# Another prologue for a two-block diffusion transformer: who issues the first loads, and what runs before the main loop

## The chip, the cores and the metric

The kernel runs on one core of one Trainium2 chip. The metric is the device time of one execution, in microseconds, all loads and stores included. The three runs shown for the kernel before gave 191.0 us as their median, from 189.62 to 192.38.

## The reference

Two DiT blocks stand one after the other, each with its own weights. The input `x` is 8 batches of 128 tokens of 144 channels, the condition 8 rows of 144. One block, cut to what matters:

```python
ada = silu(c) @ W_ada + b_ada                  # 8 x 864: six modulations of 144
shift1, scale1, gate1, shift2, scale2, gate2 = split(ada, 6)
h = layernorm(x) * (1 + scale1) + shift1
q, k, v = split(h @ W_qkv + b_qkv, 3)          # 16 heads of 9 channels
x = x + gate1 * (softmax(q @ k.T / 3) @ v @ W_proj + b_proj)
h = layernorm(x) * (1 + scale2) + shift2
x = x + gate2 * (gelu(h @ W_fc1 + b_fc1) @ W_fc2 + b_fc2)
```

## The kernel before

Everything stays in SBUF. One batch (128 tokens on 128 partitions) is the unit of attention, and four batches share one pass of the first MLP product. Each engine has its own hand-written program, and semaphores order them. In both layers a loop over slots `i` runs a software pipeline: slot `i` does the query and key products (`qkv`) of batch `i+2`, the transposes of K and Q of batch `i+1`, the scores of batch `i` (twice: `max_scores` for the row maximum, then `exp_scores` with the maximum folded into Q, after `transpose_q2`), and the values, projection and residual of batches `i-1` and `i-2`.

Fp32 operands that need more precision than the fast fp32r product gives are split: ACT writes a rounded high part (`high_part`, `high_weights`), and POOL or DVE subtracts it for a low part (`low_part`, `low_weights`, `low_qk`). A product then runs as several matmuls. `keep_warm` issues matmuls of 512 columns on zeros.

The prologue before the slots, in the order of the work:

- SP issues all loads (L279 to L297), each a `dma_start` at L220: half of `w_ada` of layer 0, then, after a memset of DVE (`cleared`), the condition `cT`, the rest of `w_ada`, its other half, batch 0 of `X`, the QKV weights `raw_q`, the constants (an identity and a row mask), the weights of layer 1's modulation, and batches 1 to 7 of `X`.
- ACT takes the exponential of the condition (L545), DVE completes the silu (L747 to L750, `silu_done`), ahead of which DVE clears whole tiles (L737 to L744); the tile `QK` is cleared after it (L752 to L756).
- PE runs ten warm matmuls (L1058), then the first three modulations of batch 0 on all partitions (L1063), then all modulations of all batches in four column groups (`ada_columns`, L986). ACT copies the first (L549) from PSUM into `MOD1`. For batch 1 PE broadcasts a row of `ada` (L1011) and ACT copies it (L509). For the other batches SP stores `ada` to DRAM (`store_ada`) and loads it back, broadcast over the partitions (`load_mod1`).
- DVE modulates batch 0 (`modulate_first`, L609 and L613). POOL makes its low part (`low_part`, L370 to L372), and modulates batches 1 and up itself (L358 to L365).
- DVE makes the low parts of the QKV weights (`low_weights_first`, L629 to L632).
- PE enters `slot(0, -2)`, `slot(0, -1)` and then the loop. `transpose_h` (L790) turns the modulated batch, ACT evacuates it (`evac_ht`, L432), `qkv` (L802) follows, ACT and DVE split the result (`split_qkv`, L443; `low_qk`, L639), `transpose_k` (L816) and `transpose_q` (L826) follow with DVE's and ACT's evacuations (`evac_kt`, L648; `evac_q1`, L451). `transpose_k` runs five warm matmuls ahead of the first three batches (L807). `first_scores` of batch 0 (L837) stands in slot 0, after batch 1 has been through the same steps. DVE reduces the scores (`neg_max`, L654), writes the maximum into Q (`split_max`, L662), and `transpose_q2` (L897) and `exp_scores` (L846) follow.

Of the kernel before, what the change touches and what calls it, by code (L numbers as in the profile page):

```python
# [5 lines left out]
def dit_two_blocks(nc, x, cond_t, w_ada, w_qkv, w_proj, w_fc1, w_fc2, marks, out):  # L6
# [41 lines left out]
    with ctx:  # L48
# [31 lines left out]
        mhalf = sb("mhalf", [P, 1])  # L80
        table = sb("table", [P, 1])
# [27 lines left out]
        ada_bank = [fc1_bank[0], b5]  # L109
        ada_dram = nc.dram_tensor("ada_scratch", (L, HP, ADA), F32, kind="Internal").ap()  # L110


        x_in = [sem("x_first_in"), sem("x_rest_in")]
# [8 lines left out]
        mod1_first = sem("mod1_first")  # L122
        mod1_first_mm = sem("mod1_first_mm")
# [85 lines left out]

        def transposes(i):  # L210

            return norms(i - 1) if i > FIRST else []
# [5 lines left out]
        def _(sp):  # L218
# [20 lines left out]
            def load_qkv(l):  # L239
                if l > 0:  # L240
                    sp.wait_ge(wq_ready, l)
                load_split(raw_q, w_qkv, l, 3 * C, raw_q_in)
# [20 lines left out]
            def load_mod1(l):  # L263
# [3 lines left out]
                for k, (b0, b1) in enumerate(((0, 2), (2, 4), (4, B))):  # L267
                    if l == 0 and k == 0:
                        continue
# [22 lines left out]
            load(X[:, 1:B, :], x[1:B, :, :].rearrange("b t c -> t b c"), x_in[1])  # L292
# [27 lines left out]
        def _(pool):  # L320
# [26 lines left out]

            def inv_std(q):
# [5 lines left out]
            def modulate(q, l, b):  # L354
# [5 lines left out]
                if l == 0 and b < 2:  # L360
                    pool.wait_ge(mod1_first, b + 1)
                else:
                    pool.wait_ge(mod1_in[min(b // 2, 2)], 16 * l if b < 2 else 16 * (l + 1))
# [30 lines left out]
            nc.gpsimd.memset(warm[:].bitcast(F32), 0.0).then_inc(warm_ready, 1)  # L394
# [5 lines left out]
            low_part(0)  # L400
            slot(0, FIRST + 1)
            pool.wait_ge(const_in, 16)
            for l in range(L):
                for i in range(-1 if l == 0 else 0, LAST + 1):
# [8 lines left out]
        def _(act):  # L413
            def high_weights(part, l, raw, w, n, arrived, hi):

                if part == 0:
                    act.wait_ge(arrived, 32 * (l + 1))
# [80 lines left out]
            def slot(l, i):  # L498
# [8 lines left out]
                if l == 0 and i == -2:  # L507
                    act.wait_ge(mod1_first_mm, 2)
                    nc.scalar.copy(MOD1[:, 1, :], b7[:, 0:3 * C]).then_inc(mod1_first, 1)  # L509
# [18 lines left out]
                if i == 0:  # L528
# [26 lines left out]
            for i in (-2, -1):  # L555
                slot(0, i)
# [16 lines left out]
        def _(dve):  # L573
# [31 lines left out]
            def modulate_first():  # L605

                dve.wait_ge(stats_done, 1)
                dve.wait_ge(mod1_first, 1)
                link(nc.vector.scalar_tensor_tensor(out=h1m[:, 0, :], in0=X[:, 0, :], scalar=mv[:, 0, 0:1],  # L609
                                                    in1=MOD1[:, 0, C:2 * C],  # L610
                                                    op0=ALU.subtract, op1=ALU.mult))
                dve.wait_ge(rstd_done, 1)
                nc.vector.scalar_tensor_tensor(out=hf[:, 0, :], in0=h1m[:, 0, :], scalar=rstd[:, 0:1],  # L613
                                               in1=MOD1[:, 0, 0:C],
# [532 lines left out]
```

## Time and profile before

| what | value |
|---|---|
| median of three runs | 191.0 us |
| the profiled execution | 191.66 us |
| its span, first to last instruction | 189.9 us |
| PE busy | 172.1 us, 91% of the span |
| DVE, ACT, POOL busy | 121.3, 116.3, 101.7 us |
| mean granted clock of TensorE | 0.972 of full speed |

The span leaves 1.8 us of the execution outside it. All times in the rows are microseconds from the span's start. The two layers take nearly the whole span. The change touches the first quarter, up to about 29 us; from there on the same loop runs.

### The profile page before, as it was taken

The page shows a single profiled execution, that of the slowest core. Times are in us where ns is not written, and L with a number is a line of the kernel's source. Part 1 is how long each engine was busy: PE and PEld are TensorE (multiplying, and loading weights), DVE is VectorE, ACT ScalarE, POOL GpSimd, SP SyncE. Part 2 cuts the span into 40 slices and gives each one's busy share as a digit, 9 for nine tenths or more (in the row PEclk, how much of TensorE's full clock was granted, in tenths as well). Part 3 has the DMA queues.
Part 4 walks back from the last instruction along what each step waited for, and adds up shares of the span by engine and source line. Part 5 has one row for each costly group of instructions (what it writes and reads, how often), then busy time and mean ns, then how long its engine had stood idle before and what let it go on. Part 6 is the DMA issues. An engine that isn't in the chain of part 4 may idle for free.

```text
span 189.9 us, 5123 instructions
## 1 busy us (share of the span) xinstructions
PE 172.1 (91%) x1857; PEld 139.5 (73%) x1857; DVE 121.3 (64%) x319; ACT 116.3 (61%) x249; POOL 101.7 (54%) x281
## 2 busy tenths in 40 slices
PE   7958889999999799978898999999997989979994
PEld 5546767888887667767786978888885767857993
DVE  6763497888897875345245977878996553444323
ACT  3225439877977777774456685887796355675230
POOL 7156736789964457742776254888842405531000
PEclk9978999999999999999999999999999687999999
DMA  4926302302620003318000002231230000000101
GB/s 121 257 63 248 136 3 72 100 10 87 161 74 23 0 3 98 117 37 254 0 0 5 0 0 73 97 95 31 67 97 0 3 0 0 3 2 16 35 20 58
DMA packets 9846, 11.71 MB, mean 62 GB/s; under 512 B 846, under 2 KB 9430, under 8 KB 9822
## 3 DMA queue, kind: packets, MB, share of 16 engines
q1 hardware_dynamic: 9822, 11.39, 20.1%
q8 instruction: 15, 0.25, 0.5%
q14 instruction: 9, 0.07, 0.1%
HBM read 10.57 MB, written 0.81 MB: 60 GB/s over the span
## 4 chain that ended last, share of the span: by engine, by line
PE 74%; DVE 8%; ACT 6%; issue 4%; POOL 4%; DMA 2%; SPq 1%; POOLq 0%; DVEq 0%; ACTq 0%
PE S L846 10%; PE bank L913 9%; PE bank L785 8%; PE bank L975 8%; PE S L957 8%; PE bank L802 6%; PE bank L940 5%; PE bank L790 4%; PE bank L816 3%; DVE nm L654 3%; PE bank L897 3%; PE bank L826 3%; PE bank L926 2%; DMA raw_q<-in_w_qkv 2%; PE bank L932 2%
## 5 line engine op out<-in xcount | busy, mean ns | idle before, releaser
L654 DVE TENSOR_REDUCE nm<-S 128x8 f32<-128x1024 f32 x32 | 38.9, 1220 | 2.5 <-PE S L837 2.0
L463 ACT ACTIVATE Pr<-S 128x1024 f32<-128x1024 f32 x32 | 33.1, 1035 | 3.2 <-PE S L846 3.0
L370 POOL TENSOR_TENSOR HS<-hf,HS 128x128 fp32r<-128x128 f32 x30 | 14.0, 466 | 32.3 <-ACT HS L426 32.3
L785 PE MATMUL bank<-warm 128*128 128x512 f32 x73 | 27.1, 470 | 1.3 <-POOL warm L394 1.3
L846 PE MATMUL S<-Q2T,KT 32*128 32x128 f32 x256 | 21.1, 282 | 3.2 <-DVE nm L654 2.1
L846 PEld LDWEIGHTS S<-Q2T,KT 32*128 32x128 f32 x256 | 16.9, 185 | 9.1 <-ACT Pr L463 4.9
L975 PE MATMUL bank<-w,GE 128*128 128x144 f32 (+1 forms) x160 | 22.7, 290 | 1.0 <-DVE HS L623 0.9
L957 PE MATMUL S<-HTM,w 128*128 128x512 f32 x80 | 23.0, 414 | 0.1
L975 PEld LDWEIGHTS bank<-w,GE 128*128 128x128 f32 (+1 forms) x160 | 21.1, 190 | 2.1 <-ACT GE L491 1.3
L837 PE MATMUL S<-KT,Q1T 27*128 27x128 f32 x256 | 19.8, 283 | 0.4 <-DVE nm L654 0.4
L351 POOL TENSOR_TENSOR rstd<-veps,mhalf 128x1 f32<-128x1 f32 x32 | 17.6, 551 | 2.7
L790 PE MATMUL bank<-ident_r,HS 128*128 128x128 f32 x96 | 14.2, 258 | 5.0 <-POOL HS L372 2.8
L913 PE MATMUL bank<-Pr,V 128*32 128x128 f32 x512 | 18.6, 290 | 0.0
L639 DVE TENSOR_TENSOR QK<-bank,QK 128x144 fp32r<-128x144 f32 x32 | 8.4, 303 | 15.5 <-ACT V L444 15.5
L785 PEld LDWEIGHTS bank<-warm 128*128 128x128 f32 x73 | 13.8, 210 | 4.9 <-POOL warm L394 1.3
L350 POOL TENSOR_SCALAR veps<-mv 128x1 f32<-128x1 f32 x32 | 6.4, 202 | 20.2 <-DVE mv L585 18.3
L802 PE MATMUL bank<-wq,HT 128*128 128x432 f32 x64 | 16.5, 381 | 0.2 <-ACT HT L432 0.2
L837 PEld LDWEIGHTS S<-KT,Q1T 27*128 27x128 f32 x256 | 15.6, 185 | 1.0 <-issue 0.8
L790 PEld LDWEIGHTS bank<-ident_r,HS 128*128 128x128 f32 x96 | 10.2, 141 | 8.3 <-issue 5.6
L491 ACT ACTIVATE GE<-S 128x512 f32<-128x512 f32 (+1 forms) x20 | 11.2, 605 | 7.9 <-PE S L957 7.9
L913 PEld LDWEIGHTS bank<-Pr,V 128*32 128x32 f32 x512 | 13.9, 116 | 2.5 <-issue 0.6
L443 ACT CAST QK<-bank 128x288 fp32r<-128x288 f32 x32 | 11.2, 406 | 7.3 <-PE bank L802 7.3
(102 smaller groups left out, 344.8 us busy)
## 6 DMA issues: line engine op xcount, KB each, us to landing
MOD<-ada_scratch SPq DMA_DIRECT2D x11, 432.0 KB, 3.6
MOD<-ada_scratch SPq DMA_DIRECT2D x2, 864.0 KB, 5.9
wada<-in_w_ada SPq DMA_DIRECT2D x4, 216.0 KB, 3.2
raw<-in_w_fc SPq DMA_DIRECT2D x2, 288.0 KB
w<-in_w_fc SPq DMA_DIRECT2D x2, 288.0 KB
out_x<-X SPq DMA_DIRECT2D x8, 72.0 KB, 1.6
X<-in_x SPq DMA_DIRECT2D x1, 504.0 KB, 5.2
raw_q<-in_w_qkv SPq DMA_DIRECT2D x2, 216.0 KB
```

Source lines behind the costliest of these rows:

```text
L351: nc.gpsimd.tensor_tensor(rstd[:, q % 2:q % 2 + 1], veps[:, q % 2:q % 2 + 1], mhalf[:], ALU.pow).then_inc(rstd_done, 1)
L370: nc.gpsimd.tensor_tensor(hs[:, LO_A:LO_A + P], h[:, 0:P], hs[:, 0:P].bitcast(F32), ALU.subtract)
L463: nc.scalar.activation(Pr[:, half * HALF:(half + 1) * HALF], S2[:], ACT.Exp, scale=SCALE).then_inc(exp_done[half], 1)
L654: nc.vector.tensor_reduce(nm[:, n % 2, half * H // 2:(half + 1) * H // 2], s1_bank(b, half)[:].rearrange("p (h t) -> p h t", t=T), AX.X, A ...
L785: nc.tensor.matmul(bank[:], warm[:, 0:P], warm[:], start=True, stop=True)
L790: last = nc.tensor.transpose(b5[:, k * T:(k + 1) * T].bitcast(F32R), HS[:, q % 2, k * P:(k + 1) * P], ident_r[:])
L802: last = nc.tensor.matmul(b5[:, 0:3 * C], HT[:, h, :], wq[:, w, :], start=(k == 0), stop=(k == 3))
L837: last = nc.tensor.matmul(s1_bank(b, half)[:, k * BANK + g * T:k * BANK + (g + 1) * T], Q1T[r, n % 2, c], KT[r, n % 3, c], start=True, sto ...
L846: last = nc.tensor.matmul(S2[:, k * BANK + g * T:k * BANK + (g + 1) * T], KT[r, n % 3, c], Q2T[r, c], start=True, stop=True)
L913: last = nc.tensor.matmul(b7[HP * g:HP * (g + 1), half * T:(half + 1) * T], V[:, n % 4, HP * h - ODD * k:HP * (h + 1) - ODD * k], Pr[:, p ...
L957: last = nc.tensor.matmul(fc1_bank[k % 4], w1[:, w, m * P:(m + 1) * P], HTM[:, g, h, :], start=(s == 0), stop=(s == 3))
L975: last = nc.tensor.matmul(fc2_bank(l, b)[:, 0:C], GE[0:rows, g, m, c:c + T], w2[0:rows, m, :], start=(m == 0), stop=(m == MT - 1))
```

## The change

The diff makes these edits:

- **Loads.** ACT now issues four loads itself, at the head of its program: both parts of `cT`, batch 0 of `X`, and the constants. SP issues the rest in another order: half of `w_ada`, its rest, `raw_q`, the other half of `w_ada`, batches 1 and 2 of `X`, batches 3 to 7, then layer 1's modulation weights. `load_mod1` loads batches 0 and 1 too, which it skipped.
- **Modulations.** PE computes shift and scale (288 columns instead of 432) for batches 0, 1 and 2 with one broadcast product each (`first_mods`) into three PSUM banks, and DVE reads them there (`modulate_first(q)`). The copies at L549 and L509 and the broadcast at L1011 go. POOL no longer modulates batches 1 and 2.
- **Splits.** DVE makes the low part of batch 0 instead of POOL. The low parts of the QKV weights are divided: POOL makes one (three pieces of 144 columns, `wq_ready`), DVE the other in one instruction (`wq_rest_ready`), and ACT casts the two halves in the other order.
- **Memsets.** Of `cT`, `HS` and `QK` only columns that nothing else writes are cleared, and all of these memsets stand ahead of the silu on DVE. The memset of `warm` moves from POOL to DVE.
- **Order.** The steps before the slots are written out. `first_scores(0)` runs right after the transposes of batch 0, before `qkv` of batch 1. On DVE `low_qk(1)` stands between the two halves of `neg_max(0)`, and `evac_kt(1)` behind `split_max(0)`. Warm matmuls before the first `exp_scores`: 33 before (10, 6, three times 5, 2), 16 after (7, 2, 2, 1, 2, 2).

The core of the diff:

```diff
             load_ada(0, 0)
-            sp.wait_ge(cleared, 1)
-            load(cT[:, 0, :], cond_t[0:P, :], cond_in)
-            load(cT[0:R, 1, :], cond_t[P:C, :], cond_in)
             load(wada[0:R + 2, 0, 1, :], w_ada[0, P:, :], wada_rest_in[0])
-            load_ada(0, 1)
-            load(X[:, 0, :], x[0, :, :], x_in[0])
             sp.wait_ge(cleared, 2)
             load_qkv(0)
-            load(consts[:], marks, const_in)
+            load_ada(0, 1)
+            for k, (b0, b1) in enumerate(((1, FIRST_NORMS), (FIRST_NORMS, B))):
+                load(X[:, b0:b1, :], x[b0:b1, :, :].rearrange("b t c -> t b c"), x_in[k + 1])
...
+            def low_weights_first():
+                n = 3 * C
+                pool.wait_ge(wq_hi, 1)
+                for c in range(0, n, C):
+                    last = nc.gpsimd.tensor_tensor(wq[:, 1, c:c + C], raw_q[:, 0, c:c + C], wq[:, 0, c:c + C].bitcast(F32),
+                                                   ALU.subtract)
+                last.then_inc(wq_ready, 1)
...
             inv_std(0)
-            low_part(0)
-            slot(0, FIRST + 1)
+            low_weights_first()
+            for q in range(1, FIRST_NORMS):
+                inv_std(q)
+                low_part(q)
...
+            nc.scalar.dma_start(cT[:, 0, :], cond_t[0:P, :]).then_inc(cond_in, 16)
+            act.wait_ge(cleared, 1)
+            nc.scalar.dma_start(cT[0:R, 1, :], cond_t[P:C, :]).then_inc(cond_in, 16)
+            nc.scalar.dma_start(X[:, 0, :], x[0, :, :]).then_inc(x_in[0], 16)
+            nc.scalar.dma_start(consts[:], marks).then_inc(const_in, 16)
             act.wait_ge(cond_in, 32)
             nc.scalar.activation(ce[:], cT[:], ACT.Exp, scale=-1.0).then_inc(silu_e, 1)
-            for part in range(2):
+            for part in (1, 0):
                 high_weights(part, 0, raw_q, wq, 3 * C, raw_q_in, wq_hi)
-            act.wait_ge(mod1_first_mm, 1)
-            nc.scalar.copy(MOD1[:, 0, :], b6[:, 0:3 * C]).then_inc(mod1_first, 1)
             act.wait_ge(dve_cleared, 1)
-            slot(0, FIRST)
+            high_part(0)
             finish_ada(0)
-            act.wait_ge(dve_cleared, 2)
+            evac_ht(0, 0)
+            high_part(1)
             act.wait_ge(pool_cleared, 1)
-            for i in (-2, -1):
-                slot(0, i)
+            split_qkv(0)
+            evac_q1(0)
+            evac_ht(1, 1)
+            high_part(2)
+            split_qkv(1)
...
+            modulate_first(0)
+            low_part(0)
+            stats(0, 1)
             low_weights_first()
+            modulate_first(1)
+            stats(0, 2)
+            low_qk(0)
+            modulate_first(2)
+            evac_kt(0)
             link(nc.vector.memset(o[:], 0.0))
             nc.vector.memset(o[:, C:C + 1], 1.0)
+            stats(0, 3)
+            neg_max(0, 0, 0)
+            low_qk(1)
+            neg_max(0, 0, 1)
+            split_max(0)
+            evac_kt(1)
...
             def transpose_k(l, b, n):
-                if n < 3:
-                    keep_warm(b4, 5)
...
+            def first_mods(b):
+                if b == 0:
+                    pe.wait_ge(wada_in[0], 16)
+                    pe.wait_ge(wada_rest_in[0], 16)
+                for k, rows in enumerate((P, R + 2)):
+                    last = nc.tensor.matmul(first_mods_bank[b][:, 0:2 * C], cs[0:rows, k, b:b + 1].broadcast_to([rows, P]),
+                                            wada[0:rows, 0, k, 0:2 * C], start=(k == 0), stop=(k == 1))
+                last.then_inc(mods_mm, 1)
...
             pe.wait_ge(warm_ready, 1)
-            keep_warm(b4, 10)
+            spare = fc1_bank[3]
+            keep_warm(spare, 7)
             pe.wait_ge(silu_done, 1)
...
+            first_mods(0)
+            first_mods(1)
             ada_columns(0)
-            keep_warm(b4, 6)
             pe.wait_ge(ident_ready, 1)
-            slot(0, -2)
-            slot(0, -1)
+            transpose_h(0)
+            keep_warm(spare, 2)
+            qkv(0, 0, 0, 0)
+            first_mods(2)
+            keep_warm(spare, 2)
+            transpose_k(0, 0, 0)
+            transpose_q(0, 0)
+            transpose_h(1)
+            first_scores(0)
+            pe.wait_ge(h_ready, 3)
+            keep_warm(b4, 1)
+            qkv(0, 1, 1, 1)
+            keep_warm(b4, 2)
```

## Rows read from the trace of the kernel before

**Rows 1.** Busy time in one slot: length; PE, PEld, DVE, ACT, POOL; granted clock; DMA.

```profile
41.47:48.00 6.53, 6.51 (x95) 5.40 (x94) 5.76 (x14) 5.12 (x13) 5.76 (x16) 1.00 0.23 70
```

**Rows 2.** Chain that ended last, 0 to 32 us: start, length, what.

```profile
3.85 3.60 DMA raw_q<-in_w_qkv
...
8.48 0.42 ACT MOD L549
...
9.01 0.38 DVE h1m L609
...
10.26 0.45 POOL HS L370
...
11.26 0.53 POOL HS L372
...
12.51 1.57 PE bank L1011 x4
14.07 1.44 PE bank L802 x4
```

**Rows 3.** Timeline of PE's matmuls: start, length, line, operation, shapes, count, [idle before].

```profile
1.30 4.33 PE L785 MATMUL bank<-warm 128*128 128x512 f32 x10 [1.30 <-POOL warm L394]
5.46 1.80 PE L1063 MATMUL bank<-wada,cs 128*128 128x432 f32 x4
7.20 1.07 PE L986 MATMUL S<-wada,cs 128*32 128x216 f32 x16
...
11.92 0.58 PE L790 MATMUL bank<-ident_r,HS 128*128 128x128 f32 x3 [2.07 <-POOL HS L372]
...
18.61 1.05 PE L802 MATMUL bank<-wq,HT 128*128 128x432 f32 x4 [0.22 <-ACT HT L432]
...
22.54 0.67 PE L837 MATMUL S<-KT,Q1T 27*128 27x128 f32 x16
...
26.17 0.54 PE L897 MATMUL bank<-ident_r,QK 128*128 128x128 f32 x4 [0.23 <-DVE QK L663]
26.54 1.40 PE L785 MATMUL bank<-warm 128*128 128x512 f32 x5
...
28.76 0.33 PE L846 MATMUL S<-Q2T,KT 32*128 32x128 f32 x2
```

**Rows 4.** Timeline of DVE.

```profile
1.63 1.12 DVE L741 MEMSET raw<- 128x1280 f32 x1 [0.22 <-issue]
...
4.49 0.23 DVE L750 TENSOR_TENSOR cs<-cT,cr 128x8 f32<-128x8 f32 x2
...
16.47 0.52 DVE L639 TENSOR_TENSOR QK<-bank,QK 128x144 fp32r<-128x144 f32 x2 [3.91 <-ACT V L444]
...
17.62 0.69 DVE L648 CAST KT<-bank 128x512 fp32r<-128x512 f32 x1 [0.20 <-PE bank L816]
...
23.25 2.36 DVE L654 TENSOR_REDUCE nm<-S 128x8 f32<-128x1024 f32 x2 [0.76 <-PE S L837]
```

**Rows 5.** Timeline of SP's queue: issuing the two loads of `raw_q`.

```profile
3.38 0.84 SPq L220 DMA_DIRECT2D raw_q<-in_w_qkv  x2
```

**Rows 6.** Timeline of ACT.

```profile
0.72 1.28 ACT L545 ACT_TABLE_LOAD   x1 [0.72 <-PEq L1140]
...
3.65 0.22 ACT L545 ACTIVATE ce<-cT 128x16 f32<-128x16 f32 x1 [1.65 <-DMA cT<-in_cond_t]
...
12.62 0.48 ACT L432 CAST HT<-bank 128x384 fp32r<-128x384 f32 x1 [2.20 <-PE bank L790]
...
18.46 0.59 ACT L451 CAST Q1T<-bank 128x512 fp32r<-128x512 f32 x1
```

**Rows 7.** DVE's groups by line and shape: the first operation of its own `low_part`.

```profile
L621 DVE TENSOR_TENSOR HS<-hf,HS 128x128 fp32r<-128x128 f32 x2 | 0.6, 292 | 0.8 <-ACT HS L426 0.8
```

**Rows 8.** Busy time in two stretches of the prologue, columns as in rows 1.

```profile
4.00:8.00 4.00, 4.00 (x25) 1.95 (x23) 3.36 (x8) 0.52 (x2) 0.89 (x3) 1.00 0.89 248
...
12.00:16.00 4.00, 4.00 (x14) 3.69 (x15) 0.49 (x3) 1.46 (x4) 2.45 (x6) 0.58 0.20 74
```

More of the change, by code:

```diff
@@ L80, in dit_two_blocks @@
         mhalf = sb("mhalf", [P, 1])
+        neg_low = sb("neg_low", [P, 1])
         table = sb("table", [P, 1])
@@ L399, in _ @@
             inv_std(0)
-            low_part(0)
-            slot(0, FIRST + 1)
+            low_weights_first()
+            for q in range(1, FIRST_NORMS):
+                inv_std(q)
+                low_part(q)
             pool.wait_ge(const_in, 16)
             for l in range(L):
-                for i in range(-1 if l == 0 else 0, LAST + 1):
+                for i in range(LAST + 1):
                     slot(l, i)
@@ L527, in slot @@
                     high_part(q0 + q)
-                if i == 0:
+                if l > 0 and i == 0:
                     nc.scalar.activation(table[:], mhalf[:], ACT.Exp)
@@ L713, in slot @@
                     normalise(n - 2)
-                if 0 <= i < B:
+                if 0 <= i < B and (l > 0 or i > 0):
                     neg_max(i, n, 1)
@@ L742, in _ @@
             nc.vector.memset(wp[:, 1, :], 0.0).then_inc(wp_cleared, 1)
-            link(nc.vector.memset(HS[:].bitcast(F32), 0.0))
-            nc.vector.memset(HS[:, :, ONES:ONES + 2].bitcast(F32), 1.0).then_inc(dve_cleared, 1)
+            nc.vector.memset(HS[:, :, ONES + 2:LO_A].bitcast(F32), 0.0)
+            nc.vector.memset(HS[:, :, ONES:ONES + 2].bitcast(F32), 1.0)
+            for third in range(3):
+                for k, fill in ((0, 0.0), (1, 1.0)):
+                    last = nc.vector.memset(heads(QK[:, third, k, :])[:, :, MAX_HI:HP].bitcast(F32), fill)
+            last.then_inc(dve_cleared, 1)
             dve.wait_ge(cond_in, 32)
@@ L751, in _ @@
             last.then_inc(silu_done, 1)
-            nc.vector.memset(QK[:, :, 0, :].bitcast(F32), 0.0)
             stats(0, 0)
-            link(nc.vector.memset(QK[:, :, 1, :].bitcast(F32), 0.0))
-            for third in range(3):
-                last = nc.vector.memset(heads(QK[:, third, 1, :])[:, :, MAX_HI:MAX_LO + 1].bitcast(F32), 1.0)
-            last.then_inc(dve_cleared, 1)
-            modulate_first()
             dve.wait_ge(const_in, 16)
             nc.vector.tensor_copy(ident_r[:], ident).then_inc(ident_ready, 1)
+            link(nc.vector.tensor_scalar(neg_low[:], low_row, -1.0, None, ALU.mult))
+            modulate_first(0)
+            low_part(0)
+            stats(0, 1)
             low_weights_first()
+            modulate_first(1)
[3 more added lines that the diff above has]
+            evac_kt(0)
             link(nc.vector.memset(o[:], 0.0))
             nc.vector.memset(o[:, C:C + 1], 1.0)
+            stats(0, 3)
[4 more added lines that the diff above has]
+            evac_kt(1)
             for l in range(L):
-                for i in range(FIRST if l == 0 else 0, LAST + 1):
+                for i in range(LAST + 1):
                     slot(l, i)
@@ L1006, in slot @@
                     fc1(l - 1, 1, i + 4)
-                if l == 0 and i == -2:
-                    pe.wait_ge(ada_ready, 1)
-                    for g in range(2):
-                        row = HP * g + 1
-                        last = nc.tensor.matmul(b7[:, AC * g:AC * (g + 1)], ident[:, row:row + 1].broadcast_to([P, P]),
-                                                ada[:, 0, :], start=True, stop=True)
-                    last.then_inc(mod1_first_mm, 1)
                 if l > 0 and i == 1:
                     fc2(l - 1, GB + 2, n - 1 - B + GB + 2)
-                if i == 0:
+                if l > 0 and i == 0:
                     first_scores(n)
```

69 lines of the change are left out of this document (29 added, 40 removed).

## The prediction

> **What bounds the kernel now.** I read the page first (PE is the busiest engine, the others are far from it), then three views. The busy times of one slot of the loop [rows 1] show PE busy for 6.51 of 6.53 us: from there on PE sets the pace, nothing of the change touches that loop, and whatever the prologue saves is kept to the end as a plain shift. So the question is only when the loop's full pace begins. I take as mark the first `exp_scores` matmul, which starts at 28.76 [rows 3]; what follows it is the same program before and after.
>
> The chain of waits over the first 32 us [rows 2] shows what the prologue is made of. It is not a PE bound but one thread that passes from engine to engine: the load of `raw_q` (lands at 3.85 + 3.60 = 7.45), two ACT casts up to 8.48, the copy of the modulation, DVE's modulation from 9.01, POOL's low part from 10.26 to 11.79, the broadcast product at L1011 (1.57), the first `qkv` (1.44, ends at 15.51). The reader is to see that PE stands on this thread mostly with work put there by order, and idles 2.07 us before 11.92 [rows 3].
>
> **The change, step by step.** I follow the thread from mark to mark; times after the change carry the word "new".
>
> *Silu.* DVE's clear of 1280 columns takes 1.12, so 0.88 ns a column [rows 4]. Ahead of the silu there stood 2708 columns; new there are 3080 (`warm` 512 and `QK` 480 come, `HS` loses 612, `cT` 8), in 15 instructions instead of 8. That is 0.33 plus some 0.2 for seven more starts. The silu ended at 4.49 + 0.23 = 4.72 [rows 4], so new at about 5.2. ACT's part hides below it: SP needs 0.84 for issuing two loads [rows 5], so four cost ACT 1.7; with the table load (1.28) and the exponential (0.22) [rows 6] that is 0.72 + 1.7 + 1.5 = 3.9, and DVE is not free before 4.4. If the table load stays at the head of ACT's program, where it stands now, all four issues slip by 1.28: the condition's second issue now ends at about 0.72 + 3 x 0.42 = 2.0 and it is there at 3.65 [rows 6], so with its issue ending at 0.72 + 1.28 + 0.84 = 2.84 it comes at 4.5, and the exponential ends at 4.7: 0 to 0.5 us late. I take 0, because the load needs no place before the instruction that uses it, and keep 0.5.
>
> *First modulations.* They were 432 columns in 1.80 from 5.46 (behind the ten warm matmuls) [rows 3]; new 288 columns, so 1.2 each, two of them, then `ada_columns` 1.05 as before [rows 3]. PE: 5.2 + 2.4 + 1.05 = 8.65 new. Seven warm matmuls at 0.43 from 1.8 end at 4.8 and cost nothing.
>
> *Modulating batch 0.* The copy (0.42) is gone, DVE reads PSUM: no row shows this operation with a PSUM operand; L639, with one, takes 0.26 for 144 columns [rows 4], so between 0.26 and the 0.38 of the SBUF form [rows 2]. From h1m at 9.01 to POOL at 10.26 passed 1.25; new from 5.2 + 1.2 = 6.4 to 7.65. Then DVE's low part: 0.29 for its first operation [rows 7], at most as much for each of two smaller ones, so up to 0.9 (POOL: 1.53). Ends by 8.5 new, just under PE's 8.65. So `transpose_h(0)` starts at 8.65 instead of 11.92: **3.3 saved.**
>
> *Up to the end of the first `qkv`.* Before: 11.92 to 15.51 = 3.6. L1011 is gone. New: transposes 0.45, copy of HT 0.48 [rows 6], `qkv` 1.05 as at 18.61 [rows 3], 0.1 for hand-overs: 2.1. Beside it, the weights: `raw_q` must be there. Its two loads were SP's seventh and eighth, issued by 4.22 [rows 5]; new they are third and fourth, issued by 0.72 + 4 x 0.42 = 2.4. With the same 3.2 us to landing they come at 5.6, with no gain at all at 7.45. In the first case ACT's casts end at 6.6, POOL's three pieces (0.45 each for 128 columns [rows 2]) at 8.1, and DVE's single instruction comes behind its low part and one batch's statistics, at about 9.0, and takes 0.5 to 0.9 for 432 columns: 9.5 to 9.9 against 9.65, when HT is there. I add 0.15. New end: 10.9 instead of 15.51: 4.6 saved so far.
>
> A rule of the Trainium skill speaks against part of this: "DMA: Bandwidth & Descriptors", section "Issuing engines are not separate DMA queues", has loads from all engines share the same 16 DMA engines, so a second issuer saves only the issuing time. The trace shows these engines 0.89 busy at 248 GB/s from 4 to 8 us [rows 8], which agrees. By that rule alone `raw_q` comes later than 5.6; the loads' rival below gives the time.
>
> *First scores.* From the end of `qkv` to DVE's `low_qk` done (16.47 + 0.52) took 1.5 [rows 2, 4], and does again: 12.4. PE meanwhile runs `first_mods(2)` (1.2) and two warm matmuls (0.5) and is free at 12.6. K and Q transposes, 0.5 each (four transposes: 0.54 [rows 3]), end at 13.6; Q's copy 0.59 [rows 6] ends at 14.2. The KT copy (0.69 [rows 4]) behind `modulate_first(2)` on DVE (12.4 to 13.2) ends at 13.9, hidden. New first scores at 14.25 instead of 22.54: 8.3 saved, but batch 1 has not been through yet.
>
> *What was put behind them.* Before, 22.54 to `transpose_q2` at 26.17 took 3.6. New: scores 0.67, one warm 0.25, `qkv` of batch 1 1.05 → 16.2; split 1.5 → 17.7. Here a wait is added: on DVE `low_qk(1)` stands in front of the second `neg_max` half, so the first half (1.2 [rows 4]) is done at 15.7, DVE idles until ACT has split batch 1, and the second half (1.2), `split_max` (0.5) and the KT copy (0.69) run from 17.7 to 20.1. PE beside it: K, H and Q transposes, HT, and `qkv` of batch 2 until 20.1, the same. Then `max_scores` of batch 1 (0.65) and two warm (0.5): `transpose_q2` at 21.3. **4.9 saved.**
>
> *To the mark.* 26.17 to 28.76 = 2.6 held five warm matmuls (1.40 [rows 3]) that ran on after the Q2 copy was done. Without them Q2 transposes, the Q2 copy (0.59) and the next three groups of transposes are 2.1. The mark stands at 23.4 instead of 28.76: **5.4 saved.**
>
> What costs nothing: the statistics and POOL's inverse deviations (none on the chain before, their loads come no later); the extra load of `MOD1` for batches 0 and 1, which is queued ahead of batch 3's, since that is needed only at the end of slot 0 (442 KB at 248 GB/s [rows 8]: up to 1.8 us if that cover is gone); the loads of the MLP weights behind it, first used in slot 1.
>
> So the profiled execution's 191.66 becomes 186.2. It lies 0.66 above the median of the runs shown, which gives **185.6**.
>
> **Rivals.**
>
> *The clock falls in the new prologue.* From 12 to 16 us the granted clock was 0.58 [rows 8], that is the lower level of 1.2 GHz for most of it, right after PE had idled 2.07 us [rows 3]; `qkv` took 1.44 there and 1.05 later, so the stretch cost about 3.6 x (1 − 1.05/1.44) = 1.0. For: only 16 warm matmuls are left of 33, and PE idles about 1 us before batch 1's K transposes. Against: 1 us is half of 2.07, and the old idle time is gone. One or two such stretches: 186.6 to 187.6. The Trainium skill ("TensorE: Matmul & The Clock Gate", section "HAM oscillation — how this bites in real kernels") says that idle gaps bring the lower level back; the trace of before agrees with it, and no row shows whether 1 us is enough.
>
> *The loads come no sooner.* `raw_q` lands at 7.45 as now, or the table load holds up ACT's issues. ACT's casts then stand until 8.5 ahead of `high_part(0)`, which moves `transpose_h(0)` to about 9.4, and `qkv` with it: 0.5 to 0.8 lost, 186.1 to 186.4. For: the DMA engines are nearly full. Against: 150 KB fewer stand ahead of `raw_q`.
>
> *The change doesn't speed it up: slower.* The thread now runs through PE: 12.5 of the 18 us from 5.2 to 23.4 are PE work in my sum. A warm matmul takes 0.43 in the first ten and 0.28 later [rows 3], so at the lower level PE's work grows by half. If the fewer warm matmuls leave the clock down, each us of PE work costs 0.5: from 10.8 us of such work on, the whole gain is gone, and with all 12.5 the kernel takes 191.0 + 0.9 = 191.9; waits that grow with it would take it past 2%. Against: the modulation products follow the seven warm ones without a gap, as before.
>
> **How the numbers follow.** Forecast 0.56, its own range 184.7 to 186.6 (bounds: DVE's instruction 0.2, PSUM operands 0.2, hand-overs, silu 0.3). Clock once or twice 0.20. Loads 0.20 (with some overlap of both). Clock down throughout 0.04. About 2% (3.8 us, below 187.2) is what a measurement here can tell from no change. Faster by over 2%: 0.55 of the forecast, 0.17 of the loads' case, 0.05 of the clock's: 0.77. Slower: 0.03, nearly all of the last case. Same: the rest, 0.20. The range takes in two stretches and late loads (187.6 + 0.4 = 188.0) and, below, the 1.4 us by which the fastest run before lies under the median, with my forecast's own lower edge: 183.9.
>
> **What would show it.** Right: the first L846 matmul (first `exp_scores`) at 23 to 24 us and every later mark shifted alike; the first H transposes at 8.5 to 9; first scores before 15; DVE idle about 1 us between the two first `neg_max` halves; slots still 6.5 long. Wrong: PE idle before the first modulations (silu or `cT` late), a granted clock of 0.5 between 8 and 23 us, `qkv` waiting for DVE's weights, POOL waiting for `MOD1` in slot 0.

## The result, and the profile after

The changed kernel takes 188.71 us (median, 187.15 to 194.06), the kernel before, beside it on the same chip, 192.26 (189.20 to 194.65). The ratio is 0.9887, 95% interval [0.9843, 0.9930]: about 2.1 us faster, not the 5.4 that were forecast, and 188.71 lies above the range. Executions more than 1.5% longer than the fastest of their kernel are left out of every ratio here; the profiled execution of the changed kernel (193.99 us, span 192.2) is one of them, and so it is read for its mechanism and not for its time.

PE's timeline after (start, duration, engine, line, operation, count, idle time before and its releaser) answers to [rows 3]:

```profile
1.93 3.35 PE L809 MATMUL S<-warm 128*128 128x512 f32 x7 [1.93 <-DVE warm L749]
5.27 5.10 PE L1008 MATMUL bank<-wada,cs 128*128 128x288 f32 x8
10.30 1.82 PE L1019 MATMUL S<-wada,cs 128*32 128x216 f32 x16
12.05 0.62 PE L814 MATMUL bank<-ident_r,HS 128*128 128x128 f32 x3
...
13.45 1.66 PE L827 MATMUL bank<-wq,HT 128*128 128x432 f32 x4
...
20.22 1.12 PE L860 MATMUL S<-KT,Q1T 27*128 27x128 f32 x16 [0.39 <-ACT Q1T L457]
...
25.06 0.53 PE L837 MATMUL bank<-ident_r,QK 128*128 128x128 f32 x4 [0.71 <-DVE QK L649]
...
28.56 0.46 PE L920 MATMUL bank<-ident_r,QK 128*128 128x128 f32 x4
...
30.82 0.33 PE L869 MATMUL S<-Q2T,KT 32*128 32x128 f32 x2
```

The start comes when it was forecast (silu done at 5.22, first modulations at 5.27), and PE stands in hardly any gap. The 5.2 holds by some luck: DVE was free at 4.18 (forecast 4.4) and then waited 0.31 us for ACT's exponential, which ended at 4.38 (forecast 3.9). But everything on PE takes nearly twice its time until about 24 us: the eight products of the first two modulations 5.10 instead of 2.4, the columns 1.82 instead of 1.07 [rows 3], `qkv` 1.66 instead of 1.05, the first scores 1.12; behind 24 us `qkv`'s and the others' usual durations are back. That is the lower clock level, 1.2 GHz. The trace's first record of the clock comes at 24.20, and the granted clock of the pages counts the time ahead of the first record as full, so here the durations are the evidence. The mark, the first `exp_scores`, stands at 30.82, 2.1 us later than before (28.76 [rows 3]) instead of 5.4 earlier.

DVE's timeline after shows the other steps ([rows 4] before):

```profile
6.38 0.31 DVE L594 BATCH_NORM_STATS2 bst<-X 128x6 f32<-128x144 f32 x1 [1.16 <-DMA X<-in_x]
...
7.14 0.23 DVE L769 CAST ident_r<-consts 128x128 fp32r<-128x128 f32 x1 [0.23 <-DMA consts<-in_marks]
...
8.00 0.36 DVE L620 SCALAR_TENSOR_TENSOR h1m<-X,mv,bank 128x144 f32<-128x144 f32 x1 [0.58 <-PE bank L1008]
...
10.01 0.64 DVE L642 SCALAR_TENSOR_TENSOR wq<-split_hi,neg_low,raw_q 128x432 fp32r<-128x432 f32 x1
...
24.48 0.52 DVE L649 TENSOR_TENSOR QK<-bank,QK 128x144 fp32r<-128x144 f32 x2 [1.88 <-ACT V L450]
```

And ACT's ([rows 6] before):

```profile
2.11 0.45 ACTq L551 DMA_DIRECT2D consts<-in_marks  x1
2.60 1.28 ACT L553 ACT_TABLE_LOAD   x1 [2.60 <-issue]
4.16 0.22 ACT L553 ACTIVATE ce<-cT 128x16 f32<-128x16 f32 x1 [0.28 <-DMA cT<-in_cond_t]
6.64 0.55 ACT L426 CAST wq<-raw_q 128x432 fp32r<-128x432 f32 x1 [2.27 <-DMA raw_q<-in_w_qkv]
```

The reader is to see four things: batch 0 and the constants arrive at 6.4 and 7.1 and DVE waits for both; a modulation reading PSUM takes 0.36 and the weights' single instruction 0.64, both inside the bounds; the table load goes behind ACT's four issues, as assumed; and `raw_q` comes at 6.6, between the 5.6 of the forecast and the 7.45 of before.

### The profile page after: what moved, and what is told of

It reads as the page before. It is cut to its first block, busy times and chain, and to the rows that moved or that the text cites. A ratio compares the mean times of both kernels' runs of the same rounds, so it can differ in the third digit from the quotient of the medians.

```text
span 192.2 us, 5097 instructions
## 1 busy us (share of the span) xinstructions
PE 175.5 (91%) x1844; PEld 139.1 (72%) x1844; DVE 119.7 (62%) x327; ACT 115.5 (60%) x246; POOL 97.9 (51%) x272
## 3 DMA queue, kind: packets, MB, share of 16 engines
q1 hardware_dynamic: 9646, 11.68, 20.2%
## 4 chain that ended last, share of the span: by engine, by line
PE 79%; DVE 8%; ACT 5%; issue 3%; POOL 3%; POOLq 0%; DVEq 0%; ACTq 0%
PE S L869 10%; PE bank L936 9%; PE bank L998 8%; PE bank L809 8%; PE S L980 8%; PE bank L827 7%; PE bank L963 5%; PE bank L814 4%; PE bank L1008 4%; PE bank L837 3%; PE S L809 3%; PE bank L849 3%; DVE nm L664 3%; PE bank L920 2%; PE bank L949 2%
## 5 line engine op out<-in xcount | busy, mean ns | idle before, releaser
L869 PE MATMUL S<-Q2T,KT 32*128 32x128 f32 x256 | 21.3, 283 | 3.2 <-DVE nm L664 2.1
L860 PE MATMUL S<-KT,Q1T 27*128 27x128 f32 x256 | 20.3, 292 | 0.4 <-ACT Q1T L457 0.4
L809 PE MATMUL bank<-warm 128*128 128x512 f32 x45 | 19.2, 491 | 0.0
L649 DVE TENSOR_TENSOR QK<-bank,QK 128x144 fp32r<-128x144 f32 x32 | 8.4, 303 | 16.2 <-ACT V L450 16.2
L936 PE MATMUL bank<-Pr,V 128*32 128x128 f32 x512 | 18.3, 284 | 0.0
L449 ACT CAST QK<-bank 128x288 fp32r<-128x288 f32 x32 | 11.3, 407 | 10.1 <-PE bank L827 10.1
L980 PEld LDWEIGHTS S<-HTM,w 128*128 128x128 f32 x80 | 13.8, 188 | 2.5 <-ACT GE L497 0.4
L432 ACT CAST HS<-hf 128x144 fp32r<-128x144 f32 x32 | 10.4, 325 | 8.1 <-DVE hf L611 5.7
```

The lines of the kernel that those rows point to most:

```text
L809: nc.tensor.matmul(bank[:], warm[:, 0:P], warm[:], start=True, stop=True)
L860: last = nc.tensor.matmul(s1_bank(b, half)[:, k * BANK + g * T:k * BANK + (g + 1) * T], Q1T[r, n % 2, c], KT[r, n % 3, c], start=True, sto ...
L869: last = nc.tensor.matmul(S2[:, k * BANK + g * T:k * BANK + (g + 1) * T], KT[r, n % 3, c], Q2T[r, c], start=True, stop=True)
L936: last = nc.tensor.matmul(b7[HP * g:HP * (g + 1), half * T:(half + 1) * T], V[:, n % 4, HP * h - ODD * k:HP * (h + 1) - ODD * k], Pr[:, p ...
L980: last = nc.tensor.matmul(fc1_bank[k % 4], w1[:, w, m * P:(m + 1) * P], HTM[:, g, h, :], start=(s == 0), stop=(s == 3))
```

## The experiments

**The drop of the clock in the kernel before, filled.** This measures what one stretch at the lower level costs the prologue, which the prediction put at 1.0 us.

```diff
-            keep_warm(b4, 6)
+            keep_warm(b4, 15)
```

> The kernel before with 15 instead of 6 warm matmuls behind the first modulations (L1067): they fill the 2.07 us in which PE idled before 11.92. If the missing gain is the clock (the profiled execution of before held a drop from 12 to 15.4 us that the new kernel has no more, and that other executions of before don't all have), this alone takes the drop away: granted clock 1.0 from 12 to 16, first exp_scores at about 26.5 instead of 28.8, time near 189.3, so a ratio near 0.99. If the new kernel's missing gain is its late loads and waits on DVE, before has nothing to win here: exp_scores at 28.8, ratio 1.00.

Measured: 192.69 us, ratio 0.9990 [0.9919, 1.0061]. Busy times and granted clock by stretch (stretch, its length, busy time and instructions of PE, PEld, DVE, ACT and POOL, granted clock, DMA share, GB/s):

```profile
11.94:15.35 3.41, 3.41 (x19) 2.84 (x18) 0.96 (x5) 1.41 (x4) 2.15 (x6) 1.00 0.16 40
65.29:68.71 3.42, 3.42 (x41) 2.66 (x39) 1.33 (x4) 1.49 (x3) 2.28 (x7) 0.50 0.00 0
148.00:159.00 11.00, 9.84 (x146) 7.74 (x147) 7.22 (x22) 7.11 (x14) 4.66 (x14) 1.00 0.01 1
```

and from PE's timeline:

```profile
9.22 3.72 PE L785 MATMUL bank<-warm 128*128 128x512 f32 x15
12.77 0.37 PE L790 MATMUL bank<-ident_r,HS 128*128 128x128 f32 x3
```

The stretch at 12 to 15.4 us is gone (1.00 where [rows 8] has 0.58), but the mark moves only from 28.76 to 28.46. This does not measure the stretch alone. The 15 warm matmuls run to 12.9, past the end of POOL's low part (12.2, itself 0.4 later than before with `raw_q`), so the first H transposes start 0.85 us later than before (11.92 [rows 3]). From there to the mark it takes 15.69 us instead of 16.84. So the stretch costs between 0.3 us, if the late start did not matter, and 1.15, if it was passed on whole; the prediction's 1.0 lies inside. This trace has one stretch at the lower level in all, near 65 us, where the profile of before has none; before has two near 148 and 155, where this one has none. The program there is the same, and so is the idle time ahead:

```profile
63.80 0.32 PE L846 MATMUL S<-Q2T,KT 32*128 32x128 f32 x2 [0.91 <-DVE nm L654]
```

and in the kernel before:

```profile
64.07 0.32 PE L846 MATMUL S<-Q2T,KT 32*128 32x128 f32 x2 [0.91 <-DVE nm L654]
```

So an idle time of 0.91 us is followed by a fall in one execution and not in another.

**The kernel before with 11 warm matmuls instead of 33** (10 to 7, 6 to 2, none ahead of the K transposes, 2 as before).

```diff
-                if n < 3:
-                    keep_warm(b4, 5)
...
-            keep_warm(b4, 10)
+            keep_warm(b4, 7)
...
-            keep_warm(b4, 6)
+            keep_warm(b4, 2)
```

> The kernel before with the warm matmuls as few as in the new one: 10 become 7, 6 become 2, and the five ahead of each of the first three K transposes go (33 become 11). Clock theory: the prologue runs longer at the lower level, 1 to 3 us slower than before. Loads theory: warm matmuls are only filler, the time stays within 0.5%.

Measured: 198.58 us, ratio 1.0290 [1.0199, 1.0382]. The clock is at the lower level from 9.4 to 16.2 and from 19.6 to 40.1; the mark stands at 30.94, and the loss goes on past it. By the ratio some 5.5 us of the 191 hang on warm matmuls that compute nothing (3.8 to 7.3 by the interval).

**The changed kernel with its warm matmuls sooner, and ten of them:**

```diff
+            nc.gpsimd.memset(warm[:].bitcast(F32), 0.0).then_inc(warm_ready, 1)
             nc.gpsimd.memset(mhalf[:], -0.5)
...
-            nc.vector.memset(warm[:].bitcast(F32), 0.0).then_inc(warm_ready, 1)
...
-            keep_warm(spare, 7)
+            keep_warm(spare, 10)
```

> The changed kernel with the memset of the warm tile back on POOL, first in its program, and ten instead of seven warm matmuls before the silu: PE starts at 1.3 instead of 1.9 and works without a gap. Clock theory: executions that stay at the lower level until 24 us become rarer, first exp_scores at about 24, time near 187 (ratio to before 0.98). Loads theory: no change against the changed kernel, whose ratio is 0.989; the three more matmuls cost up to 0.3 us.

Measured: 189.18 us, ratio 0.9789 [0.9716, 0.9862]. Stretches of its profile, columns as above:

```profile
7.34:17.60 10.26, 9.62 (x71) 5.87 (x69) 7.09 (x24) 4.25 (x13) 5.91 (x16) 1.00 0.43 122
17.60:21.00 3.40, 2.09 (x17) 1.65 (x15) 2.59 (x6) 1.68 (x5) 1.81 (x5) 1.00 1.03 351
21.00:34.65 13.65, 12.88 (x106) 9.96 (x104) 6.67 (x15) 7.26 (x16) 5.51 (x16) 0.50 0.19 59
```

and from PE's timeline:

```profile
18.92 0.53 PE L837 MATMUL bank<-ident_r,QK 128*128 128x128 f32 x4 [1.08 <-DVE QK L650]
...
26.46 0.47 PE L869 MATMUL S<-Q2T,KT 32*128 32x128 f32 x2
```

The clock rises at 7.3 and stays up until 21.0. PE idles 1.08 us ahead of batch 1's K transposes (at 18.92) and has shorter gaps behind them, and from 21.0 to 34.65 it runs at the lower level: the mark is at 26.46 instead of some 24. Three of the seven executions took 194.0 to 194.2 at the same mean clock (0.936), the other four 187.0 to 189.2. So an idle time of 1 us can be followed by a loss of 2.5 us here, and need not be. The prediction had this idle time ("1 us is half of 2.07") and took it for too short.

**The gaps filled as well.** To the version above, 9 warm matmuls in the idle times ahead of the first scores, behind the second `qkv` and ahead of the third K transposes:

```diff
+                if n == 2:
+                    keep_warm(b4, 3)
...
+            keep_warm(spare, 2)
             first_scores(0)
...
-            keep_warm(b4, 2)
+            keep_warm(b4, 6)
```

> The changed kernel with the warm tile cleared on POOL first, ten warm matmuls before the silu, and nine more in PE's idle times: two ahead of the first scores, four more behind batch 1's qkv, three ahead of the K transposes of batch 2. Clock theory: the drop that the run with ten warm matmuls alone showed from 21 to 34.7 us is gone, first exp_scores at 25, time 186 to 187.5, few executions above 190. Loads theory: the mark stands at 25 whether or not these are there, and the time is that of the changed kernel, ratio 0.98 to 0.99.

and once more, beside the next kernels:

> The version with the gaps filled, unchanged, beside the two others on one chip. If its prologue holds the clock every time and not by luck, the first exp_scores starts at 23.9 again, within 0.3, and the time stands 3 to 6 us under the kernel before's; if it was luck, a stretch at the lower level shows before 24 us.

Measured: 188.53 us, ratio 0.9839 [0.9746, 0.9931]; again, 187.76, ratio 0.9857 [0.9718, 0.9996]. PE's timeline of the first:

```profile
5.50 2.68 PE L1010 MATMUL bank<-wada,cs 128*128 128x288 f32 x8
...
9.22 0.42 PE L814 MATMUL bank<-ident_r,HS 128*128 128x128 f32 x3
...
14.60 0.67 PE L862 MATMUL S<-KT,Q1T 27*128 27x128 f32 x16
...
21.68 0.45 PE L922 MATMUL bank<-ident_r,QK 128*128 128x128 f32 x4
...
23.93 0.33 PE L871 MATMUL S<-Q2T,KT 32*128 32x128 f32 x2
```

The clock is up from 5.2 on and stays up, and the mark stands at 23.93 (again: 23.95), 4.8 us earlier than before, at nearly the forecast times. The prologue's thread was read rightly. But the profiled execution is only 3.2 us shorter than before's (188.51 against 191.66). Its later stretches at the lower level:

```profile
59.82:63.23 3.41, 3.41 (x29) 2.73 (x26) 2.08 (x5) 1.82 (x3) 0.92 (x4) 0.50 0.00 0
145.15:148.56 3.41, 3.41 (x41) 2.79 (x39) 1.69 (x4) 1.59 (x3) 1.78 (x6) 0.50 0.02 5
151.98:155.39 3.41, 3.41 (x28) 2.77 (x30) 1.25 (x6) 1.71 (x3) 0.97 (x4) 0.50 0.00 0
```

Three against the two of before: from the mark to the end 162.8 us instead of 161.1. One of the ten executions took 192.31 us, with some 20 us at the lower level in the records, so the fillers do not rule out a long fall.

**Fourteen at the start.** `keep_warm(spare, 10)` becomes 14.

> As the run with nine fillers, with 14 instead of ten warm matmuls at the start. Clock theory: executions that begin at the lower level lose 0.43 us for each of the four matmuls (1.7 us) and win back the first modulations at full clock; about the same median, fewer slow executions. Loads theory: 0 to 1.7 us slower.

Measured: 190.15 us, ratio 0.9845 [0.9764, 0.9926], which rests on the two shortest of ten executions (186.84 and 187.46; the others took 189.7 to 192.6); the first modulations at 7.42 instead of 5.50, the mark at 25.72. Four more at the lower level delay the thread by 1.8 us and bring nothing that ten did not.

**The loads put back.** The filled version with all first loads issued by SP in the order of before.

```diff
             load_ada(0, 0)
+            sp.wait_ge(cleared, 1)
+            load(cT[:, 0, :], cond_t[0:P, :], cond_in)
+            load(cT[0:R, 1, :], cond_t[P:C, :], cond_in)
             load(wada[0:R + 2, 0, 1, :], w_ada[0, P:, :], wada_rest_in[0])
+            load_ada(0, 1)
+            load(X[:, 0, :], x[0, :, :], x_in[0])
             sp.wait_ge(cleared, 2)
             load_qkv(0)
-            load_ada(0, 1)
+            load(consts[:], marks, const_in)
...
-            nc.scalar.dma_start(cT[:, 0, :], cond_t[0:P, :]).then_inc(cond_in, 16)
-            act.wait_ge(cleared, 1)
-            nc.scalar.dma_start(cT[0:R, 1, :], cond_t[P:C, :]).then_inc(cond_in, 16)
-            nc.scalar.dma_start(X[:, 0, :], x[0, :, :]).then_inc(x_in[0], 16)
-            nc.scalar.dma_start(consts[:], marks).then_inc(const_in, 16)
```

> As the run with nine fillers, with the loads undone: all issued by SP, in the order of the kernel before. Clock theory and my step on the loads differ here: by my step the new order of the loads gives 0.5 to 0.8 us (condition, QKV weights, constants sooner); if the loads share one set of DMA engines and only move about among themselves, the mark stays within 0.3 us.

Measured: 192.83 us (four executions, 186.71 to 194.48), without a ratio. In its profile the clock is at the lower level from 11.4 to 18.3, so only what lies ahead of that is compared:

```profile
9.93 0.42 PE L814 MATMUL bank<-ident_r,HS 128*128 128x128 f32 x3 [1.02 <-DVE HS L637]
```

and on DVE:

```profile
7.69 0.23 DVE L769 CAST ident_r<-consts 128x128 fp32r<-128x128 f32 x1 [1.88 <-DMA consts<-in_marks]
```

The first transposes come 0.7 us later than in the filled version (9.22), and 0.3 later than in the version below with the memset on POOL, which has the new order as well (9.66). So the new order is worth 0.3 to 0.7 us at this point, against 0.5 to 0.8 in the prediction. They wait for the constants, which DVE awaits ahead of its modulation, and not for `raw_q`, as the prediction had it. Whether the gain lasts to the mark is not shown: the shortest execution with the loads put back took 186.71 us, and the filled version 186.95 at the same mean clock (0.982).

**Only the memset of the warm tile put back on POOL,** seven warm matmuls as in the changed kernel (the first two edits of the version with ten).

> The changed kernel with one thing undone: the memset of the warm tile stands at the head of POOL's program again, so the seven warm matmuls start at about 1.30 us instead of 1.93. Theory 'the late start keeps the clock down': the granted clock rises at about 7.3 us as in the kernel before, the eight matmuls of the first two modulations and the columns take about 2.4 to 3.4 instead of 5.1, and the first exp_scores starts at 25 to 26.5 instead of 30.8 (a fall before batch 1's K transposes is still to be expected, as only two warm matmuls stand there). Theory 'seven are too few, whenever they start': the lower level lasts as far as 24 us as in the changed kernel, and the first exp_scores starts at 30 to 31.

Measured: 191.77 us, ratio 0.9981 [0.9890, 1.0072]. PE's timeline:

```profile
5.14 2.79 PE L1008 MATMUL bank<-wada,cs 128*128 128x288 f32 x8 [0.49 <-DVE cs L765]
...
9.66 0.42 PE L814 MATMUL bank<-ident_r,HS 128*128 128x128 f32 x3 [0.72 <-DVE HS L637]
...
15.04 0.67 PE L860 MATMUL S<-KT,Q1T 27*128 27x128 f32 x16 [0.51 <-ACT Q1T L458]
...
18.47 0.53 PE L837 MATMUL bank<-ident_r,QK 128*128 128x128 f32 x4 [1.08 <-DVE QK L650]
...
24.23 0.32 PE L869 MATMUL S<-Q2T,KT 32*128 32x128 f32 x2
```

The seven warm matmuls start at 1.30. Here the clock rises at 5.2, no fall follows in the prologue, though PE idles the same 1.08 us ahead of batch 1's K transposes, and the mark comes at 24.23: earlier than either theory said. Still the span is 189.4, hardly under before's 189.9, because of what follows:

```profile
59.80:66.63 6.83, 6.83 (x71) 5.21 (x69) 2.95 (x8) 3.11 (x6) 3.58 (x11) 0.50 0.00 0
145.13:151.96 6.83, 6.33 (x62) 5.05 (x63) 3.30 (x9) 2.62 (x7) 2.01 (x6) 0.50 0.00 0
155.37:158.79 3.42, 3.42 (x42) 2.66 (x40) 1.20 (x5) 1.75 (x4) 2.08 (x7) 0.50 0.00 0
```

17.1 us at the lower level instead of 6.8 between the mark and the end. 4.5 us are won in the prologue, and 4.0 are given back 35 to 135 us later. As three of its ten executions took 193.4 to 194.0 at a mean clock of 0.98 in the records, as the changed kernel's profile does, the earlier memset alone does not keep the start from the lower level. In the seven runs of versions with ten or fourteen warm matmuls at the start none of 47 executions has this sign of a late start; with seven it is 11 of 46 (eight of the changed kernel's 36, three of these ten). So a late start comes with the fewer warm matmuls ahead of the silu; why it comes in one execution and not in another stays open.

**The first scores put back** into slot 0, in the filled version:

```diff
-                if l > 0 and i == 0:
+                if i == 0:
                     first_scores(n)
...
             neg_max(0, 0, 0)
-            low_qk(1)
             neg_max(0, 0, 1)
```

(and `low_qk(1)` with `evac_kt(1)` ahead of both halves).

> The version with the gaps filled, and one part of the change undone: the first scores run in slot 0 again, after batch 1 has been through qkv and its transposes, and DVE makes low_qk(1) and evac_kt(1) ahead of both halves of neg_max(0). Theory of the prediction (the place of the first scores sets when transpose_q2 can start): first scores at about 18.5 to 19 instead of 14.6, both halves of neg_max 2.4, split_max 0.5, so transpose_q2 at about 23 instead of 21.7 and the first exp_scores at 25 to 25.5 instead of 23.9: 1 to 1.5 us lost. Rival 'the place is hidden anyway, because the second half of neg_max waits for batch 1 either way': the first exp_scores within 0.4 us of 23.9.

Measured: 190.34 us (four executions, 187.44 to 191.26). PE's timeline:

```profile
10.04 0.45 PE L814 MATMUL bank<-ident_r,HS 128*128 128x128 f32 x3
...
19.38 0.67 PE L862 MATMUL S<-KT,Q1T 27*128 27x128 f32 x16
...
23.01 0.54 PE L922 MATMUL bank<-ident_r,QK 128*128 128x128 f32 x4 [0.23 <-DVE QK L674]
...
25.34 0.32 PE L871 MATMUL S<-Q2T,KT 32*128 32x128 f32 x2
```

The mark falls 1.4 us back. But 0.8 of that stands there before the changed place is reached: the clock rose at 7.23 in this execution (5.21 in the filled version's profile), and the first H transposes start at 10.04 instead of 9.22. Such a lateness is passed on: in the version with fourteen the first modulations are 1.9 us late and the mark 1.8. So the place of the first scores is worth some 0.6 us, as an estimate, and the shortest executions at the same mean clock (0.982) agree: 187.44 against 186.95. That is less than the 1 to 1.5 of the prediction's theory, and hardly more than the 0.4 of the rival, that it is hidden anyway; the run does not separate the two.

**The idle times at the end of a layer's attention filled,** in the filled version:

```diff
+                if i in (B - 1, B):
+                    keep_warm(b6, B + 2 - i)
                 if 0 <= i <= B:
                     pair_y(i, n)
```

> The version with the gaps filled, and more filling at the end of each layer's attention: three warm matmuls ahead of the last scores of slot 7, where PE idles 0.92 us, and two in slot 8, where it idles 0.57. Theory 'the stretches at the lower level around 60, 145 and 152 us follow these two idle times, and they give back what the prologue wins': the stretches near 60 and 145 us are gone or fewer, the part from the first exp_scores to the end falls from 162.8 (three stretches) to 158 to 161.3 (none to two), and the median stands at 185 to 186.5. Rival 'they come whatever PE does there': the same stretches stand in the trace, from the first exp_scores to the end it takes 162.5 to 163, and the median stays at 188.

Measured: 188.99 us, ratio 0.9936 [0.9883, 0.9989]. The edit missed its aim:

```profile
59.22 0.33 PE L871 MATMUL S<-Q2T,KT 32*128 32x128 f32 x2 [0.92 <-DVE nm L665]
...
66.61 0.95 PE L809 MATMUL bank<-warm 128*128 128x512 f32 x3
```

The 0.92 us lie in slot 6, and the added matmuls run in slots 7 and 8. The stretches at 60.1 and 145.5 stay; the third one, near 152, is gone. Yet from the mark to the end it takes 162.9: with 6.8 us at the lower level the other traces have 161.1 to 161.4, so the fillers themselves seem to cost what the third stretch had. This run does not settle whether filling slot 6 would pay.

**The changed kernel again,** twice:

> The changed kernel once more, to see an execution whose clock rises early. Clock theory: where the clock has risen by about 8 us, the first modulations take 1.2 us each, first exp_scores comes at about 24, and the rest of the forecast's 5.4 us is what before loses in its own drop. Loads theory: even then exp_scores comes only at 26 or later, since the constants land at 7.1 (DVE's first modulation waits) and DVE's QKV weights come at 10.7.

> The changed kernel itself, unchanged, beside the version above on one chip. Theory 'its prologue is at the lower level in some executions and not in others': times in two groups, about 187 to 189.5 and about 193.5 to 194 (mean granted clock 0.98 in the records), and a profile with either the first exp_scores at 24 us or at 30.8. Rival 'the changed kernel is 2 us faster throughout': one group around 188.7.

Measured: 191.49 us (four executions), ratio 0.9807 [0.9717, 0.9898], profile at the lower level until 24.16 and mark at 30.77; and 189.80, ratio 0.9913 [0.9851, 0.9976], with a third kind of start:

```profile
5.14 5.09 PE L1008 MATMUL bank<-wada,cs 128*128 128x288 f32 x8
...
14.78 1.35 PE L1008 MATMUL bank<-wada,cs 128*128 128x288 f32 x4
...
27.42 0.33 PE L869 MATMUL S<-Q2T,KT 32*128 32x128 f32 x2
```

The first two modulations at the lower level (5.09), the third at full speed (1.35, its clock up from 14.8 on), and the mark at 27.42. The 1.08 us of idle time ahead of batch 1's K transposes stand in this trace too (at 21.66), without a fall behind them until 62.6. No trace of the changed kernel itself shows a start with the clock up early.

## Why the prediction was wrong, step by step

**The thread was right.** With the clock up, start times in us (the last column changes only the memset of the warm tile):

| step | forecast | gaps filled | memset on POOL |
|---|---|---|---|
| first modulations | 5.2 | 5.50 | 5.14 |
| first H transposes | 8.65 | 9.22 | 9.66 |
| first scores | 14.25 | 14.60 | 15.04 |
| `transpose_q2` | 21.3 | 21.68 | 21.98 |
| mark | 23.4 | 23.93 | 24.23 |

Of the 0.8 in the last column all is lost ahead of the first H transposes, on a term that the sum did not have: DVE's modulation was put right behind the product (at 6.4), but batch 0 of `X` lands at 6.4 and the constants, which DVE awaits ahead of the modulation, at 7.1. DVE's idle time between the two first `neg_max` halves was forecast at about 1 us and is 0.93 with the clock up. `raw_q`, on which the loads' rival hung, is a us late and hurts nothing. No run undoes the new modulations or the divided splits by themselves; what they give is read from these start times alone.

The Trainium skill, "DMA: Bandwidth & Descriptors", section "Issuing engines are not separate DMA queues", gives a second issuer no more than the issuing time that it saves. The rows agree on the sharing (`raw_q` landed 1 us later than its earlier issue alone would give). Order and second issuer together were worth 0.3 to 0.7 us at the first H transposes; no run parts the two.

**The first step that failed: the plain shift.** "Whatever the prologue saves is kept to the end as a plain shift" took the time behind the mark for a constant. It is not:

| trace | mark | lower level behind it, us | mark to end, us |
|---|---|---|---|
| before with the drop filled | 28.46 | 3.4 | 159.6 |
| before | 28.76 | 6.8 | 161.1 |
| changed | 30.82 | 6.8 | 161.4 |
| changed, last | 27.42 | 6.8 | 161.2 |
| gaps filled | 23.93 | 10.2 | 162.8 |
| first scores put back | 25.34 | 10.2 | 162.6 |
| memset on POOL | 24.23 | 17.1 | 165.1 |
| loads put back | 27.33 | 17.1 | 164.9 |
| ten warm | 26.46 | 18.4 | 165.8 |

A stretch that begins in the last us of the span is left out. A line through these is 158.2 + 0.41 for each us at the lower level, within 0.4 (the changed kernel's second profile, 164.5 with 13.7, lies 0.7 above it). The same work of PE stands behind the mark in all of them. By the line a stretch of 3.4 us costs 1.4, and most stretches lie near the end of a layer's attention, where PE idles for 0.9 and 0.6 us.

In the executions that the ratios take in, the changed kernel has 10.1 us at the lower level in the records and 188.5 us (mean of 23), the one before 6.5 us and 190.4 (mean of 40). As an estimate from the marks: 28.6 before; after 24.2 in 21 of the 23 and 27.4 in two that took 190.4 and 190.6, so 24.5; 4.1 won. Behind the mark, 190.4 − 1.8 − 28.6 = 160.0 before and 188.5 − 1.8 − 24.5 = 162.2 after; 2.2 given back. What is left is the 1.9 by which the two means differ. The split hangs on the marks, of which only profiles show any: by the line alone, from the times and the mean clocks, the marks would be 27.7 and 24.3, so 3.4 won and 1.5 given back. So of the 5.4 us, 1.3 to 2.0 were never there (0.8 of them in the thread, some in the two later starts, the rest in the mark of before), and 1.5 to 2.2 were lost far behind the change.

Why more stretches fall behind the mark after the change is not settled. The idle times are the same, only earlier; the two rows with 0.91 us above show that length alone does not decide.

**The second: the size of the clock rival.** It named the fewer warm matmuls, which the runs bear out, and the idle time ahead of batch 1's K transposes, behind which one trace falls and two do not; but it gave "down throughout" only 0.04. Two traces of the changed kernel have the lower level until 24 us, one until 14.8. For the others only time and mean clock are known; taking 1.8, 158.2 and 0.41 a us off each time gives an estimate of the mark: 23.4 to 24.8 in 26 of 36 executions, 27.6 to 27.8 in two, 30.6 to 31.3 in eight. The estimate holds where no fall lies ahead of the mark (24.15 for 24.23 with the memset on POOL, 30.84 for 30.82), and is 2.5 to 3 us too early where one does (24.0 for 26.46 with ten warm, 24.3 for 27.33 with the loads put back). Five of the 26 have 20 to 25 us at the lower level and took 191.9 to 193.8, so a second fall, as with ten warm, is likely in them. The three groups lie where the traces have 24.23 (memset on POOL), 27.42 and 30.8. So in about one execution in four or five the clock rises only at about 24 us, and the whole gain is gone. The price was too low as well: each us of PE work was to cost 0.5, so that the gain would be gone from 10.8 us on. In the version with the memset on POOL PE is busy for 10.9 us from 5.14 to 17.4, the work that the changed kernel does at the lower level, and there the mark comes 6.6 us later (30.82 against 24.23): 0.6 us for each, so the forecast's gain is gone from 9 on. The prediction took "half" from rows that understate it: the 1.44 of `qkv` is only its piece of the chain [rows 2], and its matmuls ran for 1.92 in the same trace, against 1.05 later:

```profile
13.58 1.92 PE L802 MATMUL bank<-wq,HT 128*128 128x432 f32 x4
```

That the start could begin at the lower level was also given too small a chance. The reason against it, "the modulation products follow the seven warm ones without a gap, as before", was true and did not help: PE was nearly without a gap from 1.93 to 20 us, and the level stayed.

Where the fall follows an idle time, the Trainium skill's "TensorE: Matmul & The Clock Gate", section "HAM oscillation — how this bites in real kernels", names idle gaps of PE as what brings the lower level back, in a kernel whose gaps are DMA waits longer than any idle time here. Here the version with ten warm matmuls falls behind 1.08 us (level down from 21.0 to 34.65), and two other traces with the same 1.08 us do not fall; the measurements say that such a gap can be followed by a fall and need not be.

**The version to keep** is the one with the gaps filled: 188.53 and 187.76 us, no late start in ten executions (by the estimate above), and its ratio to the kernel before is below 1 both times. Its interval overlaps the changed kernel's, so against that one it is better by estimate only.

## What to carry to other kernels

A prologue is not only a thread of waits: it also brings PE's clock up, and matmuls that "only" keep it warm belong into the sum with what they buy (some 5.5 us of 191 here); a new idle time of 1 us on PE is a risk to be priced, or filled, before counting the gain. Before carrying a saving to the end as a shift, compare two profiles of the same kernel: if the part behind the mark differs by more than the saving's tolerance, the saving will be blurred by as much. And for each instruction that is moved to the front, ask when its own load lands, not only its producer.

## What the runs showed of the hardware that was not expected

- The clock can stay at 1.2 GHz for over 20 us while PE has matmuls with hardly a gap (1.93 to 20.2 us in the changed kernel's profile), and with three more warm matmuls, begun 0.6 us sooner, it rose at 7.34 us, during the first modulations (5.73 to 9.17).
- The same program with the same 0.91 us of idle time falls to the lower level in one execution and not in another; a stretch of 3.4 us costs 1.4 us behind the mark, where PE is the bound (0.41 a us), and between 0.3 and 1.15 in the prologue before.
- ACT's table load (1.28 us) ran behind four DMA issues of 0.41 to 0.45 us that stood ahead of the activation, with 0.04 us between.
